# Row filter of a wavelet kernel: LH and HL in a bank each instead of their sum and difference

### What does this kernel compute?

```python
aW, dW = _dwt_last(x)
_, u_LH = _dwt_axis(aW, -2)
u_HL, _ = _dwt_axis(dW, -2)
gm = jnp.sqrt(u_LH ** 2 + u_HL ** 2 + 1e-08)
g = 1.0 / (1.0 + gm ** 2 / _K ** 2)
u_k = x + up(g * u_LH) + up(g * u_HL)          # up: linear resize 259 -> 512
y = jnp.einsum('bchw,oc->bohw', u_k, conv_w) + conv_b[None, :, None, None]
# then layer norm over the 64 channels with weight and bias, and relu
```

### What was edited?

The table `sums` goes. The row filter uses the plain bands: a bank holds LH or HL for one block of 128 rows over all 259 columns, 35 columns a piece, with as many pieces as before. ScalarE squares two banks at a time out of PSUM; VectorE adds LH and HL of the two banks out of PSUM with a reduction over the bank. The copies of sum and difference and the fold go. VectorE copies one bank of the column filter and ScalarE three, where each copied two. The gate's steps are 2 x 257 wide where they were 4 x 131, the last product is one instruction where it was two, and the order of the steps on both engines changes; the gate runs one to two images closer to the filter. The code behind the last image is reordered to match.

```diff
 BW = P // 2 + 3
 HB = 64
 QW = HB // 2 + 3
-HALF = P + 3
 MAIN = 2 * P
 TAIL = L - MAIN
...
-    sums = np.stack((bands, bands * np.array([1.0, -1.0], np.float32)[:, None]), axis=3)
     tail = np.zeros((TROWS, TIMG, 2, TAIL, TIMG), np.float32)
     for i in range(TIMG):
         tail[:, i, :, :, i] = full[:, MAIN:, H - TROWS:].transpose(2, 0, 1)
     last = np.zeros((P, TP), np.float32)
     last[0:TP] = tail.reshape(TP, TP)
-    return np.concatenate((bands.reshape(P, -1), sums.reshape(P, -1), last), axis=1)
+    return np.concatenate((bands.reshape(P, -1), last), axis=1)
...
-        rec = sb("rec", [P, 2, 4, HALF])
-        resid = sb("resid", [P, 4, HALF])
-        scaled = sb("scaled", [P, 2, 2, HALF])
+        rec = sb("rec", [P, 2, 2, L])
+        resid = sb("resid", [P, 2, L])
+        scaled = sb("scaled", [P, 2, L])
 
         x_rows = sb("x_rows", [P, 2, B, RG // 2, 2, W])
         m_out = sb("m_out", [P, 2, 2, L])
...
-        sq, _ = part(y_sq, P, 0, (2, 2, 2, HALF))
-        sd, at = part(z, P, 0, (XB, 2, 2, 2, HALF))
-        energy, at = part(z, P, at, (4, HALF))
-        logd, at = part(z, P, at, (4, HALF))
+        sq, _ = part(y_sq, P, 0, (2, 2, 2, L))
+        detail, at = part(z, P, 0, (XB, 2, L))
+        energy, at = part(z, P, at, (2, L))
+        logd, at = part(z, P, at, (2, L))
...
         def w_bank(v):
-            return banks[:, 4 + v, 0:2 * HALF].rearrange("p (s n) -> p s n", s=2)
-
-        def w_banks(blk):
-            return banks[:, 4 + 2 * blk:6 + 2 * blk, 0:2 * HALF].rearrange("p h (s n) -> p h s n", s=2)
+            return banks[:, 4 + v, 0:L]
 
...
             def w_part(s, r, v, k):
 
                 rows, at = slice(HB * r, HB * r + HB), HB // 2 * r
-                blk, q, f = v // 2, 2 * (v % 2) + k // 2, k % 2
+                blk, f = v // 2, v % 2
                 for c in range(2):
-                    last = nc.tensor.matmul(w_bank(v)[HB * c:HB * c + HB, :, HB * (k // 2) + at:HB * (k // 2) + at + QW],
-                                            hfilt[rows, s % 2, q, 1 - f, P * blk + HB * c:P * blk + HB * c + HB],
-                                            sums[rows, q, f, :, at:at + QW], start=(r == 0 and k == 0),
-                                            stop=(r == 1 and k == 3), skip_group_check=True)
+                    last = nc.tensor.matmul(w_bank(v)[HB * c:HB * c + HB, HB * k + at:HB * k + at + QW],
+                                            hfilt[rows, s % 2, k, 1 - f, P * blk + HB * c:P * blk + HB * c + HB],
+                                            bands[rows, k, f, at:at + QW], start=(r == 0 and k == 0),
+                                            stop=(r == 1 and k == NB - 1), skip_group_check=True)
                 return last
 
...
-            def copy_sd(i4, s, blk):
+            def squares(i4, s, blk):
 
                 i = XB * i4 + s
                 act.wait_ge(w_done, 4 * i + 2 * blk + 2)
-                if blk == 0 and not (isinstance(i, int) and i < XB):
-                    act.wait_ge(scaled_done, i - XB + 1)
-                nc.scalar.copy(sd[:, s, blk].rearrange("p h s n -> p h (s n)"),
-                               banks[:, 4 + 2 * blk:6 + 2 * blk, 0:2 * HALF]).then_inc(sd_done[blk], 1)
-
-            def squares(i4, s):
-
-                i = XB * i4 + s
-                act.wait_ge(folded, i + 1)
-                if not (isinstance(i, int) and i == 0):
-                    act.wait_ge(energy_done, i)
-                nc.scalar.activation(sq, sd[:, s], ACT.Square, scale=0.5 ** 0.5 / K_GATE).then_inc(sq_done, 1)
+                if blk == 0 and not (isinstance(i, int) and i < 2):
+                    act.wait_ge(energy_done, i - 1)
+                nc.scalar.activation(sq[:, s % 2, blk], banks[:, 4 + 2 * blk:6 + 2 * blk, 0:L], ACT.Square,
+                                     scale=1.0 / K_GATE).then_inc(sq_done[blk], 1)
 
...
-                if one:
-                    copy_sd(*ago(i4, s, 1), 1)
-                if two:
-                    squares(*ago(i4, s, 2))
-                if after:
-                    copy_h(*ahead, 1)
-                if after:
-                    copy_h(*ahead, 3)
                 if two:
                     log(*ago(i4, s, 2))
                     exp(*ago(i4, s, 2))
-                copy_sd(i4, s, 0)
+                if one:
+                    squares(*ago(i4, s, 1), 1)
+                if after:
+                    for q in range(1, NB):
+                        copy_h(*ahead, q)
+                squares(i4, s, 0)
 
...
-            def fold(i4, s):
-
-                for done in sd_done:
-                    dve.wait_ge(done, XB * i4 + s + 1)
-                nc.vector.tensor_tensor(sd[:, s, :, 1, :, 0:HALF - P], sd[:, s, :, 0, :, P:HALF],
-                                        sd[:, s, :, 1, :, 0:HALF - P], ALU.add).then_inc(folded, 1)
+            def add_details(i4, s, blk):
+
+                i = XB * i4 + s
+                dve.wait_ge(sq_done[blk], i + 1)
+                if blk == 0 and not (isinstance(i, int) and i < XB):
+                    dve.wait_ge(scaled_done, i - XB + 1)
+                both = banks[:, 4 + 2 * blk:6 + 2 * blk, 0:L].rearrange("p f n -> p n f")
+                nc.vector.reduce_sum(detail[:, s, blk], both, AX.X).then_inc(added[blk], 1)
 
             def energies(i4, s):
 
                 i = XB * i4 + s
-                dve.wait_ge(sq_done, i + 1)
+                for done in sq_done:
+                    dve.wait_ge(done, i + 1)
                 if not (isinstance(i, int) and i == 0):
                     dve.wait_ge(resid_done, i)
-                parts = sq.rearrange("p k h s n -> p (k h) s n")
-                nc.vector.tensor_tensor(energy, parts[:, :, 0], parts[:, :, 1], ALU.add).then_inc(energy_done, 1)
+                nc.vector.tensor_tensor(energy, sq[:, s % 2, :, 0], sq[:, s % 2, :, 1], ALU.add).then_inc(energy_done, 1)
 
             def gate(i4, s, part):
 
                                                    ALU.add, ALU.mult).then_inc(resid_done, 1)
                 if part == 1:
                     dve.wait_ge(resid_done, i + 1)
-                    nc.vector.scalar_tensor_tensor(scaled[:].rearrange("p k h n -> p (k h) n"), resid[:], -2.0,
-                                                   sd[:, s].rearrange("p k h s n -> p (k h) s n")[:, :, 0],
+                    for done in added:
+                        dve.wait_ge(done, i + 1)
+                    nc.vector.scalar_tensor_tensor(scaled[:], resid[:], -2.0, detail[:, s],
                                                    ALU.add, ALU.mult).then_inc(scaled_done, 1)
                 if part == 2:
                     dve.wait_ge(scaled_done, i + 1)
                     if not (isinstance(i, int) and i < 2):
                         dve.wait_ge(m_stored[u], 16 * (XB // 2) * i4 + 16 * (s // 2))
-                    r = rec[:, u].rearrange("p (k h) n -> p k h n", k=2)
-                    nc.vector.tensor_tensor(m_out[:, u, :, 0:P], scaled[:, :, 0, 0:P], r[:, :, 0, 0:P], ALU.mult
-                                            ).then_inc(m_done, 1)
-                    nc.vector.tensor_tensor(m_out[:, u, :, P:L], scaled[:, :, 1], r[:, :, 1], ALU.mult
-                                            ).then_inc(m_done, 1)
+                    nc.vector.tensor_tensor(m_out[:, u], scaled[:], rec[:, u], ALU.mult).then_inc(m_done, 1)
 
...
+                if one:
+                    add_details(*ago(i4, s, 1), 0)
+                if three:
+                    gate(*ago(i4, s, 3), 2)
+                if two:
+                    gate(*ago(i4, s, 2), 0)
+                if one:
+                    add_details(*ago(i4, s, 1), 1)
                 if after:
                     copy_h(*ahead, 0)
-                if three:
-                    gate(*ago(i4, s, 3), 0)
+                if one:
+                    energies(*ago(i4, s, 1))
                 if two:
-                    energies(*ago(i4, s, 2))
-                if after:
-                    copy_h(*ahead, 2)
-                if three:
-                    gate(*ago(i4, s, 3), 1)
-                    gate(*ago(i4, s, 3), 2)
-                if one:
-                    fold(*ago(i4, s, 1))
+                    gate(*ago(i4, s, 2), 1)
 
```

More of the change, by code:

```diff
@@ L163, in build @@
     m_dram = nc.dram_tensor("m_scratch", (NIMG, MPAD, L), F32, kind="Internal").ap()
-    nb, ns = NB * 2 * BW, NB * 4 * BW
+    nb = NB * 2 * BW
     x_tail = x.rearrange("b (k j i) h w -> i (b k j) h w", i=TIMG, j=TGROUP // TIMG)
@@ L178, in build @@
         bands = sb("bands", [P, NB, 2, BW])
-        sums = sb("sums", [P, NB, 2, 2, BW])
         tail_band = sb("tail_band", [TP, TP])
@@ L244, in build @@
         bands_in = sem("bands_in")
-        sums_in = sem("sums_in")
         const_in = sem("const_in")
@@ L261, in build @@
         w_done = sem("w_done")
-        sd_done = [sem(f"sd_done{k}") for k in range(2)]
-        folded = sem("folded")
-        sq_done = sem("sq_done")
```

(70 more changed lines are left out.)

### What does the profiler show before the change?

How to read it: one execution, slowest core, us unless ns; L and a number is a source line. 1 busy time by engine, 2 the same in 40 slices (tenths; PEclk the granted TensorE clock), 3 DMA queues, 4 the chain that set the end, 5 groups by cost and what they waited for, 6 DMA issues and landing times.

```text
span 1735.4 us, 143083 instructions
## 1 busy us (share of the span) xinstructions
PE 1588.7 (92%) x58896; PEld 1236.5 (71%) x58896; DVE 1451.1 (84%) x3050; ACT 1506.7 (87%) x2615; POOL 562.8 (32%) x1054
## 2 busy tenths in 40 slices
PE   6899999999999985999999999999999999999993
PEld 6898899999999983566666666666666666666661
DVE  1788888888888853898899889888988898889894
ACT  2799999999999956899889988988899899889893
POOL 0000000000000001355555554555555555555555
PEclk9899999999999988999999999999999999999996
DMA  6799999999999944899999999999999999999995
GB/s 193 219 292 281 290 294 292 295 288 293 285 292 284 290 122 130 244 307 306 308 302 309 309 304 291 321 302 308 309 302 298 321 304 304 310 305 309 308 295 146
DMA packets 310479, 488.59 MB, mean 282 GB/s; under 512 B 36520, under 2 KB 242344, under 8 KB 310440
## 3 DMA queue, kind: packets, MB, share of 16 engines
q1 hardware_dynamic: 260232, 351.54, 68.5%
q0 software_dynamic: 50208, 136.52, 21.9%
HBM read 317.25 MB, written 170.66 MB: 281 GB/s over the span
## 4 chain that ended last, share of the span: by engine, by line
PE 37%; DMA 31%; issue 18%; DVE 8%; POOL 2%; POOLq 1%; SPq 1%; DVEq 1%; ACT 0%; ACTq 0%
DMA out_dram<-z 22%; PE banks L516 14%; PE banks L527 10%; DMA y<-in_x_dram 9%; DVE z L1084 3%; PE banks L662 3%; PE banks L675 3%; PE banks L707 2%; POOL out_dram L466 2%; PE banks L690 2%; PE banks L645 2%; DVE z L1027 2%; DVE vr L1050 1%; POOLq L466 1%; PE banks L602 1%
## 5 line engine op out<-in xcount | busy, mean ns | idle before, releaser
L466 POOL DMA_DIRECT2D out_dram<-z x1038 | 556.6, 537 | 501.3 <-DVE z L1027 208.0
L516 PE MATMUL banks<-bands,y 64*64 64x70 f32 x16384 | 476.4, 223 | 43.6 <-DMA y<-in_x_dram 25.1
L516 PEld LDWEIGHTS banks<-bands,y 64*64 64x64 f32 x16384 | 452.4, 134 | 55.4 <-issue 54.9
L527 PE MATMUL banks<-sums,x_rows 64*64 64x70 f32 x16384 | 484.4, 223 | 6.9 <-issue 5.9
L527 PEld LDWEIGHTS banks<-sums,x_rows 64*64 64x64 f32 x16384 | 457.0, 133 | 12.1 <-issue 6.9
L859 ACT ACTIVATE y<-banks,b_scaled,lnw_col 128x512 f32<-128x512 f32 x520 | 414.4, 797 | 0.0
L1084 DVE TENSOR_TENSOR z<-banks,y 128x512 f32<-128x512 f32 x520 | 334.0, 684 | 78.5 <-DMA out_dram<-z 42.9
L855 ACT ACTIVATE y_sq<-banks,b_cent 128x512 f32<-128x512 f32 x520 | 365.5, 703 | 3.0 <-PE banks L675 2.9
L849 ACT ACTIVATE q_sb<-banks,row_w 128x320 f32<-128x320 f32 x520 | 248.8, 538 | 101.4 <-PE banks L645 94.1
L662 PE MATMUL banks<-x_rows,w_cent 64*64 64x512 f32 x2080 | 297.4, 614 | 22.6 <-issue 16.8
L645 PEld LDWEIGHTS banks<-w_cent,m_rows 64*64 64x64 f32 x10400 | 230.4, 134 | 120.7 <-issue 109.7
(11 more groups left out here) (40 smaller groups left out, 1288.3 us busy)
## 6 DMA issues: line engine op xcount, KB each, us to landing
x_rows<-in_x_dram SPq DMA_DIRECT2D x520, 256.0 KB, 5.4
out_dram<-z POOLq DMA_DIRECT2D x1038, 128.0 KB, 4.8
y<-in_x_dram SPq DMA_DIRECT2D x256, 512.0 KB, 5.2
m_scratch<-m_out SPq DMA_DIRECT2D x128, 259.0 KB
m_rows<-m_scratch SPq DMA_DIRECT2D x130, 194.2 KB
m_rows<-m_scratch SPq DMA_DIRECT2D x130, 129.5 KB
x_rows<-in_x_dram SPq DMA_DIRECT2D x8, 192.0 KB
sums<-in_bands_dram SPq DMA_DIRECT2D x1, 536.0 KB, 9.6
```

Source lines behind the costliest of these rows:

```text
L466: pool.dma_start(out[b, :, bass.ds(low + g, 1), :].rearrange("c h w -> c (h w)"), z[g * C:(g + 1) * C, u if r >= 0 else 1 - u, t, :]).then ...
L516: last = nc.tensor.matmul(h_bank(q)[HB * c:HB * c + HB, :, HB * k + at:HB * k + at + n], x_in[rows, s, k, P * q + HB * c:P * q + HB * c + HB],
L527: last = nc.tensor.matmul(w_bank(v)[HB * c:HB * c + HB, :, HB * (k // 2) + at:HB * (k // 2) + at + QW], hfilt[rows, s % 2, q, 1 - f, P * b ...
```

### How fast was the old version?

| | |
|---|---|
| time, median of 3 runs | 1744.89 us (1733.73 to 1748.32) |
| profiled execution | 1737.12 us, span 1735.4 us |
| PE busy | 1588.7 us, 92% |
| DVE busy | 1451.1 us, 84% |
| ACT busy | 1506.7 us, 87% |
| POOL busy | 562.8 us, 32% |
| DMA | 488.59 MB, mean 282 GB/s |
| first stage | from 0 to about 620 us, no work on POOL |
| second stage | from about 660 us to the end |

### What was predicted before the run?

VectorE was to be the fullest engine, the DMA floor close by: 4.37 us an image instead of 4.49, 15 us less; with about 2 us for the table and 3 for the tail, 20 in all, giving 1726 us, range 1700 to 1780.

### Faster or slower?

Slower: a run takes 10.9% more time than it did.

The changed kernel takes 1936.26 us (median of 4 runs) where the kernel before takes 1746.61 us; the ratio is 1.1091, with a 95% interval from 1.1024 to 1.1158. The ratio leaves out the slowest run of the changed kernel (1958.9 us), which was over 1.5% above its fastest. The forecast was 1726 us. The profiled execution took 1933.42 us, its span is 1931.7 us.

A forecast was written before the change was run, and what follows sets the result against it.

The forecast's parts named there:

- ScalarE 3.9 us, VectorE 7 x 0.61 = 4.27 us, DMA 4.32 us, so 4.37 us an image: First stage: packed work of each engine and the loads' floor, giving 4.37 us an image where 4.49 stood.
- the order of waits closes the ring: First stage before the change: no engine is alone at its limit; waits between engines set the 4.49 us an image.
- The bank handover: First stage: a PSUM bank is free only after ScalarE, then VectorE, read it; PE waiting 0.2 us longer gives 1785 us.
- The costs of single operations: First stage: VectorE's wide operations start 0.60 us apart; ScalarE's new squares and copy take about 0.5 us each.
- The slow strided sum: VectorE's sum reads two PSUM banks interleaved; if 0.2 us longer than a copy, 4.8 us an image, kernel 1785 us.
- The gain of 15 us: First stage: 0.12 us less for each of 128 images, from 4.49 to 4.37 us.
- the 303 GB/s of the sum: Second stage's DMA rate, applied to the first stage's 1.31 MB an image: 4.32 us, a floor close by.
- TensorE was to gain at most 0.3 us an image: First stage: row filter columns fall from 70 to 35, instruction count stays; PE gains at most 0.3 us an image.
- the missing half megabyte: The half megabyte table no longer loaded, saving about 2 us.
- the shorter tail: Between the stages: fewer images left to gate after the last filters, saving about 3 us.

### Why was the prediction wrong?

The kernel became 190 us slower, mainly because of waits that the new order of VectorE's and ScalarE's work made, and not because of the work. Two waits ended up ahead of the operations that free TensorE's PSUM banks: one for the store of an older `m_out`, one for ScalarE's log and exp. With two more buffers for `m_out` and the second pair of squares and its sum taken early, and every instruction otherwise as changed, the kernel took 1740.1 us against 1735.6 us of the kernel before on the same chip (ratio 1.0018, 0.9998 to 1.0038). Reordering alone, with the product late and the second pair early on two buffers, was not run.

- **"ScalarE 3.9 us, VectorE 7 x 0.61 = 4.27 us, DMA 4.32 us, so 4.37 us an image": the step that failed.** It took the pace of the stage from the fullest engine. The changed kernel needed 6.10 us an image, where the kernel before needed 4.59 in the same stretch, with VectorE busy 361 of 500 us and ScalarE 322. The prediction said itself that "the order of waits closes the ring", and then didn't follow the new order through.
- **The wait that it didn't name: the store of `m_out`.** The product into `m_out` moved from last in VectorE's step to second. The store that it waits for is still issued by SyncE at the same point of the column filter, and took 4.63 us to land in the step shown; before, the product came 6.8 us after its issue, now VectorE was ready 2.8 us after it and stood for 1.88 us, with the gate step, the second sum and a copy, three operations, behind it, two of them freeing banks. With four buffers for two and nothing else changed the kernel took 1798.2 us, ratio 1.0345 instead of 1.1091. With the product alone moved behind these three, still on two buffers, it took 1811.9 us, ratio 1.0425.
- **The bank handover was named as the strongest way to a slower kernel, and mis-sized.** The prediction said that PE might wait 0.2 us or so, an image 4.8 us, the kernel 1785 us. It counted squares and sum, and left out what stands between them in program order: log and exp ahead of the second squares on ScalarE, the gate's first step, which needs this exp, ahead of the second sum on VectorE. The chain with four buffers shows 3.3 us from the first squares to the end of the second sum, and 5.15 us an image. Taking squares and sum early, on two buffers, gave 1850.7 us (ratio 1.0641), since the store's wait stayed.
- **The two are parts of one ring and do not add.** Taken from the ratio of 1.1091, the cure of the store alone is worth 0.075, that of the order alone 0.045, both 0.107.
- **The clock made the waits dearer, by the smaller part.** TensorE waited 1.71 us for the sum until 399.89 us in the changed kernel. Its granted clock was 1.00 for the first 0.9 us of work behind this wait, and 0.50, the 1.2 GHz level, from 401.0 to 404.2 us. From 100 to 600 us it was 0.91 on average where it was 1.00, and TensorE was busy 393.7 / 82 = 4.80 us an image where it had been 475.1 / 108.9 = 4.36. In two stretches of the changed kernel (250 to 300 and 320 to 348 us) the clock stayed at 1.00, and twelve images there took 5.80 us each; against 6.10 on average this puts the clock's share at about 0.3 of the 1.51 us an image, an estimate. The kernel with squares and sum early on two buffers had a clock of 0.99 and still took 5.50 us. The Trainium skill, "TensorE: Matmul & The Clock Gate", section "HAM oscillation — how this bites in real kernels", describes matmul bursts with waits between them that each start at the lower clock. This trace agrees in that the low clock came with the waits, and was 1.00 from 100 to 620 us in the kernel with both cures; it differs in that the burst started at 1.00 and fell within it.
- **The costs of single operations were right.** The sum out of PSUM over two banks took 695 ns, a copy 681. ScalarE's 3.9 us an image, too, is what it was busy with both cures (419.3 / 108 = 3.88). Only the widths were a little off: squares and gate steps are 2 x 259 = 518 wide, where the text before the result said 2 x 257 and 514. The Trainium skill, "VectorE: DVE Perf Modes", section "The perf-mode tier table (the rule you actually need)", puts `tensor_reduce` at the basic rate wherever it reads, out of PSUM too; the trace agrees in that the sum over two banks took no longer for each value read than the copy out of one, 1.34 against 1.33 ns. The slow strided sum that the prediction allowed for did not come.
- **The gain of 15 us that a pace of 4.37 us an image should have brought isn't there either.** With both cures an image took 4.63 us where it took 4.59 before. The prediction had VectorE as the fullest engine. It is busy 475.7 of 500 us there, level with TensorE's 475.3, and the DMA is at 0.93 and 287 GB/s, as before the change (0.93 and 290), not at the 303 GB/s of the sum. Its round takes 4.47 us, not 4.27, as the addition of the two squares starts 0.82 us after the operation ahead of it instead of 0.60: it waits for the gate's first step, which reads the buffer that it writes. That is a price of the cure, which put the two side by side. Which of VectorE, TensorE and the loads holds the pace was not tested; the chain of the work that ended last went through TensorE and the loads of the images, 73.5% and 19.7% of it, and not through VectorE. ScalarE's relief (419 us busy instead of 469) bought nothing.
- **TensorE was to gain at most 0.3 us an image, and no gain shows.** With both cures it was busy 475.3 / 108 = 4.40 us an image where it had been 4.36. In that kernel the records of 35 columns (two a matmul) follow each other every 14.8 ns, those of 64 to 70 columns every 18.0 ns, but the row filter runs by itself in only 6 of 32 places. The second stage stayed as it was (303 GB/s, the same busy times). What the missing half megabyte and the shorter tail are worth was not measured apart.

### What carries over to other kernels?

Before a sum of busy times is believed, each operation that frees a shared buffer is to be looked up in its engine's program order, with all that stands ahead of it and what that waits for; a wait that was free at the end of a step may cost the whole pipeline when it moves ahead of such an operation. When a change leaves every engine less busy and the kernel slower, read the waits as a circle and look for the one that comes from outside it, here a DMA. Work moved from one engine to another may buy nothing: here, with the waits cured, ScalarE went from 469 to 419 busy us of 500 and VectorE from 440 to 476, and the time stayed as it was.

### What did the runs show of the hardware that was not expected?

- Halving a matmul's columns from 70 to 35 (64x64 weights, fp32) brings little: records of 64 to 70 columns of the column filter came every 18.0 ns, those of 35 columns of the row filter every 14.8 ns. In the kernel before, the row filter's own records of 70 columns came every 17.6 ns (49 in 0.86 us).
- A wait of TensorE of 1.71 us was followed, 1.1 us after it ended, by 3.2 us at the 1.2 GHz level. But waits of up to 1.9 us in the same kernel (320 to 348 us) left the clock at 1.00, as did those with four buffers, at most 0.7 us each and one in every image.
- A store of 259 KB took 4.6 us to land while the DMA's share was 0.80 and its rate 262 GB/s, below the 0.92 and 290 GB/s of the kernel before: with less traffic it still was not there in the 2.8 us that the new order left it.
